# Byte masks cast and transposed by DMA, in a two-layer graph attention kernel

### Which function is being tuned?

```python
def layer0(h, adj, beta):
    norm2 = jnp.linalg.norm(h, axis=1, keepdims=True)
    cos = beta * (h @ h.T) / (norm2 @ norm2.T + 1e-7)
    P = softmax(cos + (1.0 - adj) * -1e9, axis=1)
    return P @ h

def layer1(h, adj, ff0_w, ff1_w, attn_w, g1, b1, g2, b2):      # two heads
    x_norm = ln(h, g1, b1)
    mask = (adj > 0) | eye
    for i in range(2):
        hi = x_norm @ ff0_w[i].T
        e = leaky_relu((hi @ attn_w[i, :c])[:, None] + (hi @ attn_w[i, c:])[None, :])
        att = softmax(where(mask, e, -9e15), axis=1) @ hi + h
        h_next += elu(ln(att, g2, b2) @ ff1_w[i].T) / 2
    return h_next

h = maximum(layernorm(x), 0);  x = x + layer0(h, adj, beta)
h = maximum(layernorm(x), 0);  x = x + layer1(h, adj, ...)
```

### Which lines change?

GpSimd issues transfers that cast `adj` from float32 to bytes in memory, eight for each block of 512 rows, two blocks ahead. The byte matrix is then read as 16-bit elements, each of two neighbouring keys, and a transposing transfer issued by SyncE writes the mask of a turn into SBUF, in both layers; the mask of one key tile is every second byte. The rows of `x`, `x1`, `h1` and the output are taken in the matching order. The mask transposes of TensorE, the mask copies of ScalarE, the stores of masks and the loads of `adj` into SBUF go. Scores of a pair of key tiles lie in two neighbouring PSUM banks, and one exponential takes 1024 columns. ScalarE makes the high halves of all pairs (before: one in four, VectorE the rest), and the values follow six key tiles behind. The loads and stores of the first layer's epilogue move from GpSimd's queue to SyncE's.

```diff
-GJ = 4
-SLOTS = 2
-UNR = GJ * SLOTS
-LAG = (7, 2)
+UNR = 8
...
-    mask_d = nc.dram_tensor("mask_scratch", [NB * NQ, P, UNR * BLK], U8, kind="Internal").ap()
+    PPB = TPB // 2
+    PPT = UNR // 2
...
+    NCAST = 4
+    CC = N // NCAST
...
+    adj_rows = adj.rearrange("(c p w) n -> c p w n", p=P, w=2)
+
+    adj8_d = nc.dram_tensor("adj8_scratch", [N, N // 2], U16, kind="Internal").ap()
+    adj8_rows = adj8_d.bitcast(U8).rearrange("(c w p) n -> c p w n", p=P, w=2)
...
-        adj_sb = sb("adj_sb", [P, SLOTS, TPB, GJ * P])
-        m_sb = sb("m_sb", [P, MBUF * UNR * BLK], U8)
+        m_sb = sb("m_sb", [P, MBUF * PPT * BLK], U16)
...
-        maskT = ctx.enter_context(nc.psum_tensor("maskT", [P, 2, 2 * BLK], BF16))
-        acc = pb("acc", [P, 4, BLK])
+        acc = pb("acc", [P, 6, BLK])
...
-        scores = acc[:, 0:2, :]
+        scores = acc[:, 0:4, :].rearrange("p (s h) n -> p s (h n)", s=2)
...
-        def mask_pair(q, pair):
-            return m_sb[:, ds((q % MBUF) * (UNR * BLK) + pair * 2 * BLK, 2 * BLK)]
+        m_8 = m_sb[:].bitcast(U8)
+
+        def mask_pair(q, r):
+            return m_8[:, ds((q % MBUF) * (UNR * BLK) + r * 2 * BLK, 2 * BLK)].rearrange("p (n w) -> p w n", w=2)
 
         def mask_at(q, u):
-            return m_sb[:, ds((q % MBUF) * (UNR * BLK) + u * BLK, BLK)]
+            return mask_pair(q, u // 2)[:, u % 2, :]
...
+            def load_mask(b, q):
+                sp.dma_start_transpose(
+                    m_sb[:, ds((q % MBUF) * (PPT * BLK), PPT * BLK)].rearrange("p (c n) -> p c n", c=PPT),
+                    adj8_d[ds(b * BLK, BLK), ds(q * (PPT * P), PPT * P)]).then_inc(mask_in, 16)
...
+            sp.wait_ge(cast_first[0], 2 * 16)
+            load_mask(0, 0)
...
+            def load_rows(n):
+
+                if n > 1:
+                    sp.wait_ge(x1_out, (n - 1) * 16)
+                    sp.wait_ge(h1_done, n - 1)
+                sp.dma_start(xb[:].rearrange("p (c w) d -> p c (w d)", w=2),
+                             x_t[:, (n - 1) * PPB:n * PPB, :]).then_inc(x_blk_in, 16)
...
+            for b in range(NB):
+                if b:
+                    sp.wait_ge(cast_in[b % 2], (2 * NCAST) * 16 * ((b + 1) // 2))
+                for q in range(NQ):
+                    if b == 0 and q < MBUF:
+                        continue
+                    if b == 0 and q % 2 == 0:
+                        sp.wait_ge(cast_first[q // 2], 2 * 16)
+                    sp.wait_ge(pw_made, (b * NQ + q - 1) * PPT + 1)
+                    load_mask(b, q)
+                    if b and q == 0:
+                        load_rows(b)
+                    if b and q == 4:
+                        store_x1(b)
+                    if b and q == 5:
+                        store_h1(b)
...
+            def next_mask(b, q):
+                sp.wait_ge(p_made, b * NT + (q - 1) * UNR + 1 + S1 // 2)
+                load_mask(b, q)
...
+            def cast_rows(blk, i, s):
+                for c in range(PPB * blk, PPB * (blk + 1)):
+                    pool.dma_start(adj8_rows[c, :, :, i * CC:(i + 1) * CC],
+                                   adj_rows[c, :, :, i * CC:(i + 1) * CC]).then_inc(s, 16)
+
+            def cast_block(blk):
+                for i in range(NCAST):
+                    cast_rows(blk, i, cast_in[blk % 2])
+
+            for i in range(NCAST):
+                cast_rows(0, i, cast_first[i])
+            cast_block(1)
...
-                pool.dma_start(xb[:], x_t[:, ds(blk * TPB, TPB), :]).then_inc(x_blk_in, 16)
                 pool.wait_ge(rl_done, n)
+                if blk + 2 < NB:
+                    cast_block(blk + 2)
                 chain(pool.tensor_tensor(ta0[:], oc[:, 0:TPB, 0:D], bc(rl[:, 0:TPB], TPB), ALU.mult))
                 pool.wait_ge(x_blk_in, n * 16)
-                link(pool.tensor_tensor(xb[:], ta0[:], xb[:], ALU.add), x1_done, n, True)
-                pool.dma_start(x1_t[:, ds(blk * TPB, TPB), :], xb[:]).then_inc(x1_out, 16)
+                link(pool.tensor_tensor(xb[:], ta0[:], xb[:], ALU.add), x1_done, n)
...
-            def last_high_weights(pair, first):
+            def high_weights(pair, r, first):
 
                 act.wait_ge(pw_made, pair + 1)
                 if not first:
                     act.wait_ge(pv_done, 2 * (pair - PRING) + 2)
-                act.copy(p_16[:, PRING - 1, 0, :], e_sb[:, EBUF - 1, :]).then_inc(phi_made, 1)
+                act.copy(p_16[:, r, 0, :], e_sb[:, r, :]).then_inc(phi_made, 1)
...
             def turn0(b, q, first=False, after=None):
-                for u in range(UNR):
-                    s = b * NT + q * UNR + u
-                    if u == 0 and not first and not (is_zero(b, q - 1)):
-                        act.wait_ge(mask_out, (b * NQ + q - 1) * 16)
-                        act.wait_ge(pw_made, b * (NT // 2) + (q - 1) * (UNR // 2))
-                    if u == 2 and not is_zero(b, q):
-                        act.wait_ge(mcopy_done, b * (NT // 2) + q * (UNR // 2))
-                        store_mask(b * NQ + q - 1, q + NQ - 1)
-                    pair = b * (NT // 2) + q * (UNR // 2) + u // 2
-                    if u % 2:
-                        act.wait_ge(mask_done, s + 1)
-                        act.copy(mask_pair(q, u // 2), maskT[:, u // 2 % 2, :]).then_inc(mcopy_done, 1)
-                    elif not first:
+                for r in range(PPT):
+                    pair = b * (NT // 2) + q * PPT + r
+                    if not first:
                         act.wait_ge(p_made, pair - EBUF + 1)
-                    act.wait_ge(scores_done, s + 1)
-                    act.activation(e_sb[:, u // 2 % EBUF, (u % 2) * BLK:(u % 2 + 1) * BLK], scores[:, u % 2, :], ACT.Exp,
+                    act.wait_ge(scores_done, pair + 1)
+                    act.activation(e_sb[:, r, :], scores[:, r % 2, :], ACT.Exp,
                                    bias=beta_n[:, 0:1], scale=beta_s[:, 0:1]).then_inc(exp_done, 1)
-                    if u == 1 and not is_zero(b, q):
-                        last_high_weights(pair - 1, is_zero(b, q - 1))
-                    if u == LAG[0] - 1 and after:
+                    if not (first and r == 0):
+                        high_weights(pair - 1, (r - 1) % PRING, first or (is_zero(b, q - 1) and r == 0))
+                    if r == PPT - 1 and after:
                         after()
...
             def turn0(b, q, first=False):
-                for r in range(UNR // 2):
-                    pair = b * (NT // 2) + q * (UNR // 2) + r
-                    e = e_sb[:, r % EBUF, :]
-                    dve.wait_ge(exp_done, 2 * pair + 2)
-                    dve.wait_ge(mcopy_done, pair + 1)
-                    dve.tensor_tensor(e, e, mask_pair(q, r), ALU.mult).then_inc(pw_made, 1)
+                dve.wait_ge(mask_in, (b * NQ + q + 1) * 16)
+                for r in range(PPT):
+                    pair = b * (NT // 2) + q * PPT + r
+                    dve.wait_ge(exp_done, pair + 1)
+                    dve.tensor_tensor(e_sb[:, r, :].rearrange("p (w n) -> p w n", w=2),
+                                      e_sb[:, r, :].rearrange("p (w n) -> p w n", w=2), mask_pair(q, r), ALU.mult)\
+                        .then_inc(pw_made, 1)
                     if not (first and r == 0):
                         low_weights(pair - 1, r - 1)
-                    if r == UNR // 2 - 1:
-                        continue
-                    if not first:
-                        dve.wait_ge(pv_done, 2 * (pair - PRING) + 2)
-                    dve.wait_ge(pw_made, pair + 1)
-                    dve.tensor_copy(p_16[:, r % PRING, 0, :], e).then_inc(phi_made, 1)
...
-            def mask_T(b, q, u):
-
-
-                slot, j = u // GJ, u % GJ
-                if j == 0:
-                    pe.wait_ge(adj_in[slot], (b * NQ + q + 1) * 16)
-                if u % 2 == 0 and not (is_first(b, q) and u < 4):
-
-                    pe.wait_ge(mcopy_done, b * (NT // 2) + q * (UNR // 2) + u // 2 - 1)
-                for t in range(TPB):
-                    upper = adj_sb[:, slot, t, j * P:(j + 1) * P].bitcast(BF16)[:, 1::2]
-                    ins = pe.transpose(maskT[:, u // 2 % 2, (u % 2) * BLK + t * P:(u % 2) * BLK + (t + 1) * P], upper,
-                                       ident_b[:])
-                ins.then_inc(mask_done, 1)
-
-            def scores_of(b, q, u):
-                keys = ds((q * UNR + u) * P, P)
+            def scores_of(b, q, r):
                 rows = ds(b * BLK, BLK)
-                if is_first(b, q) and u < 2:
+                if is_first(b, q) and r < 2:
                     pe.wait_ge(lo_done, 2 * NCH)
                 else:
-                    pe.wait_ge(exp_done, b * NT + q * UNR + u - 1)
-                for i, (kk, rr) in enumerate(((xT_hi, xT_hi), (xT_hi, xT_lo), (xT_lo, xT_hi))):
-                    ins = pe.matmul(scores[:, u % 2, :], kk[:, keys], rr[:, rows], start=(i == 0), stop=(i == 2))
```

(133 more changed lines are left out.)

### What did one profiled run look like?

The page is one execution under the profiler, slowest core; times in us unless marked ns, Lnnn a source line. Parts: engine busy times, 40 slices in busy tenths (PEclk is TensorE's granted clock), DMA queues, the critical chain, the costliest instruction groups (busy, mean ns, idle before and its releaser), DMA issues.

```text
span 3596.4 us, 113494 instructions
## 1 busy us (share of the span) xinstructions
PE 3208.2 (89%) x44812; PEld 2774.4 (77%) x44812; DVE 3287.9 (91%) x4553; ACT 1577.1 (44%) x2159; POOL 703.9 (20%) x585
## 2 busy tenths in 40 slices
PE   3999999999999999999968988899988888888887
PEld 3777777777777777777758888888888888888887
DVE  5999888998889898889979999999999999999997
ACT  6887887877878778778763000000000000000000
POOL 6022201222112222112200212211212211112220
PEclk7999999999999999999989999999999999999998
DMA  3666666666666666666631111111111111111111
GB/s 80 213 206 196 205 198 198 203 197 197 200 199 199 198 198 204 194 198 204 203 94 53 51 43 57 52 57 58 51 48 52 58 57 52 56 44 57 57 46 36
DMA packets 202009, 446.88 MB, mean 124 GB/s; under 512 B 11552, under 2 KB 28576, under 8 KB 201632
## 3 DMA queue, kind: packets, MB, share of 16 engines
q1 hardware_dynamic: 164400, 341.15, 31.3%
q10 hardware_dynamic: 30688, 78.65, 5.9%
q0 software_dynamic: 6544, 21.01, 2.3%
HBM read 361.01 MB, written 79.76 MB: 123 GB/s over the span
## 4 chain that ended last, share of the span: by engine, by line
PE 50%; DVE 30%; issue 15%; ACT 2%; POOL 1%; DVEq 1%; DMA 0%; SPq 0%; ACTq 0%; POOLq 0%
DVE p_sb L950 17%; PE acc L1116 17%; PE acc L1098 14%; PE acc L1086 13%; PE maskT L1074 4%; DVE p_sb L804 3%; DVE p_sb L821 2%; DVE e_sb L813 2%; DVE es L763 1%; DVE oc L962 1%; PE aux L1155 1%; PE aux L1172 1%; ACT e_sb L629 1%; DVE es L766 1%; DVE v_raw L982 1%
## 5 line engine op out<-in xcount | busy, mean ns | idle before, releaser
L1116 PE MATMUL acc<-v,p_sb 128*128 128x129 f16 (+1 forms) x24576 | 1465.0, 221 | 210.5 <-DVE p_sb L950 195.2
L1116 PEld LDWEIGHTS acc<-v,p_sb 128*128 128x128 f16 x24576 | 1434.2, 98 | 239.3 <-DVE p_sb L950 209.5
L950 DVE SCALAR_TENSOR_TENSOR p_sb<-v_raw,xT,m_sb 128x512 f32<-128x512 uint8 (+2 forms) x2048 | 1509.9, 809 | 54.0 <-PE acc L1116 52.5
L1098 PEld LDWEIGHTS acc<-v_raw,p_sb 128*128 128x128 f16 x12288 | 787.8, 98 | 313.0 <-issue 67.2
L1098 PE MATMUL acc<-v_raw,p_sb 128*128 128x129 f16 (+1 forms) x12288 | 881.0, 220 | 48.9 <-DVE p_sb L804 42.6
L629 ACT ACTIVATE e_sb<-acc,beta_n,beta_s 128x512 f32<-128x512 f32 x1024 | 801.9, 785 | 248.5 <-PE acc L1086 247.1
L1086 PE MATMUL acc<-xT 128*128 (+1 forms) x3072 | 835.9, 381 | 1.2 <-ACT e_sb L629 1.2
L813 DVE TENSOR_TENSOR e_sb<-e_sb,m_sb 128x1024 f32<-128x1024 f32 x512 | 650.9, 1271 | 180.2 <-ACT e_sb L629 171.4
L804 DVE TENSOR_TENSOR p_sb<-e_sb,p_sb 128x1024 f16<-128x1024 f32 x512 | 657.6, 1284 | 0.0
L625 ACT CAST m_sb<-maskT 128x1024 uint8<-128x1024 bf16 (+1 forms) x512 | 518.5, 1013 | 63.5 <-PE maskT L1074 29.4
L1074 PE MATMUL maskT<-ident_b,adj_sb 128*128 128x128 bf16 x4096 | 397.2, 220 | 34.9 <-issue 34.9
(11 more groups left out here) (148 smaller groups left out, 1270.1 us busy)
## 6 DMA issues: line engine op xcount, KB each, us to landing
adj_sb<-in_adj_dram SPq DMA_DIRECT2D x256, 1024.0 KB, 5.4
mask_scratch<-m_sb ACTq DMA_DIRECT2D x128, 512.0 KB, 3.0
m_sb<-mask_scratch SPq DMA_DIRECT2D x128, 512.0 KB, 3.3
v_raw<-w_scratch ACTq DMA_DIRECT2D x14, 512.0 KB, 4.9
v<-in_x_dram SPq DMA_DIRECT2D x8, 512.0 KB, 3.6
xb<-in_x_dram POOLq DMA_DIRECT2D x16, 256.0 KB, 5.7
x_scratch<-xb POOLq DMA_DIRECT2D x16, 256.0 KB, 4.3
h_scratch<-hb POOLq DMA_DIRECT2D x16, 256.0 KB, 2.8
```

The source lines that it names most:

```text
L950: ins = dve.scalar_tensor_tensor(out=p_sb[:, u % PRING, k, :], in0=v0_flat[:, ds((b % 2) * KB + k * BLK, BLK)], scalar=cpk[:, k, ds(jt, 1) ...
L1098: ins = pe.matmul(acc0(t), weights[:, wh, t * P:(t + 1) * P], v0[:, ds((q * UNR + u) * (2 * VP) + vh * VP, VW)], start=(first and t % 2 == ...
L1116: ins = pe.matmul(acc1(k, t), p_w[:, u % PRING, k, t * P:(t + 1) * P, wh], v1_16[:, ds(jt * (2 * HW) + (2 * k + vh) * HL, VW)], start=(fir ...
```

### How long did it take before?

| | us |
|---|---|
| time, median of 3 (lowest to highest) | 3595.21 (3594.55 to 3595.65) |
| the profiled execution: time, span | 3598.01, 3596.4 |
| busy over the span: TensorE, VectorE, ScalarE, GpSimd | 3208.2, 3287.9, 1577.1, 703.9 |
| first layer, 1000 to 1400 us: TensorE, VectorE, ScalarE, GpSimd | 378.55, 354.30, 318.53, 70.33 |
| second layer, 2100 to 2500 us: TensorE, VectorE, ScalarE, GpSimd | 355.46, 384.76, 14.42, 71.17 |

### What was expected?

TensorE was taken to bound the first layer, VectorE and TensorE in step the second. The terms summed as 3595 - 244 (mask transposes) + 25 (waits) = 3376 us, in a range of 3325 to 3570.

### Faster or slower?

The kernel now needs 10.2% more time.

| | before | after |
|---|---|---|
| time, median of 4 (us) | 3594.88 | 3960.37 |
| span of the profiled execution (us) | 3596.4 | 3956.6 |
| first mask product of VectorE (us) | 87.6 | 140.4 |
| first to last mask product, the first layer (us) | 1740.9 | 1997.4 |
| last mask product to the end (us) | 1767.9 | 1818.8 |

The changed kernel is slower: ratio 1.1021, 95% interval 1.1002 to 1.1040. The differences of the last three rows, 52.8 + 256.5 + 50.9, make up the 360.2 us between the two spans. Most of it lies in the first layer.

What follows compares the result with a forecast made beforehand.

Steps and rivals of the forecast that it cites:

- The step that failed: First-layer transfers: loading adj, 51.6% of the transfer engines, about 57 us, must fit a 95 us block along with the transposes.
- The rival that the prediction named: First-layer transfers: casts or transposes at half rate make a block about 120 us, time 3760 us; chance of slower 0.25.
- The gain in the first layer: TensorE loses eight mask transposes a pair, about 0.48 us; a block 15.3 us, sixteen blocks 244 us.
- 25 us for waits: First layer: some 25 us taken off the gain for waits between three nearly full engines and for the block boundary.
- TensorE still set the pace: First layer: TensorE still bounds at 2.95 us a pair, with VectorE at about 2.6 us.
- reading every second byte: Mask read at every second byte, priced at nothing in the second layer; first-layer mask product kept at 1.271 us a pair.
- the slack: GpSimd before the first epilogue product: eight casting transfers, 6.9 us of issues, fit in 9.06 us of slack.
- its work and its bound: Second layer: work unchanged, VectorE and TensorE in step as the bound; no time added.

### Why was the prediction wrong?

The forecast was a gain of 219 us, to 3376 us, with 3570 as the upper bound; the kernel took 3960.37, 10.2% more than before. The parts of the 584 us between forecast and time: 438 us that went with the casts in the first layer, 53 us at the start, 51 us in the second layer, and 37 us by which the gain was priced too high. They make 579.

**The main cause.** In each of 14 blocks GpSimd issues eight casts of `adj` at once (the burst). For about 46 us the transfer engines are full, and a mask transpose issued in that time lands after 42.3 us instead of 5.5. VectorE then waits 30.5 us for it, and the whole pipeline with it: 425.9 us in all. With these casts left out the wait was zero, the first layer 438.3 us shorter and the time 3517.49 us; with the same casts issued one by one, three pairs of key tiles apart, the wait was 37.8 us and the kernel took 3535.69 us, 0.9838 of the time before.

**The step that failed.** The prediction checked the transfers by their sum alone: "Loading adj took 51.6% of the transfer engines, about 57 us of a block, and must now fit a block of 95 us along with the transposes." It asked whether the traffic fits on average, and it does: the burst takes about 46 us of a 129.7 us block, and with the casts issued one by one the traffic fits at 73% of the engines' time. It did not ask when a transpose must land, so the wait for a late mask stood in its sum at nothing; it measured 425.9 us. With two mask buffers, SyncE may issue a transpose only once the mask before last is used up, about one turn ahead. A turn is some 12 us (1559.1 us for 128 turns with the casts left out), and in the block shown the lead was 11.8 us (42.3 us to land less 30.5 of wait). Anything that delays the transpose for longer stops VectorE. The rival that the prediction named, casts or transposes at half the rate and 3760 us, had the right sign but neither the kind nor the size: the casts ran faster than priced, at 42 us of the 16 engines a block (31.5% of 400 us for three bursts) against the 57 us taken over from the loads of `adj`.

**Why so late.** In these traces the transfer engines take turns between the two queues by packets, not by bytes. While VectorE waited, 1537 packets of the cast (about 1.9 KB written each) went with 1741 of the transpose (about 250 bytes); in ten microseconds inside that wait, 515 went with 517. A transpose has about 2,100 packets of under 512 bytes (537904 for 256 transposes on the page), as many as the eight casts of a burst have (6528 in three bursts), so it ends when the burst ends. Two runs moved this as it should. Masks loaded by plain transfers of 1 KB rows, the same bytes in a quarter of the packets, landed in 16.3 us; casts cut into pieces a quarter as long let a transpose land in 19.2 us, with the same bytes ahead of it. Both fell less than fourfold. An estimate from the queues' shares of the 16 engines, divided by their packets: a cast packet held an engine 0.30 us and a transpose packet 0.03, so the 128 or so turns that a transpose needs on each engine (some 2,050 packets on 16 engines) make 42 us, as measured. With the cast in pieces a turn was 0.10 + 0.03 us, and 128 of them make 16 of the 19.2 us; with plain loads it was 0.30 + 0.06 us, and 32 of them make 11.5 of the 16.3 us. So the packet turn is the larger part of it, and 3 to 5 us stay open. A transpose issued behind the burst also keeps SyncE: the issue alone took 20.05 us in the block shown, against 1.3 to 2.2 us with the casts left out, and whatever SyncE issues next has to wait. Both times overshot their forecasts, 3658 and 3757 us, because a second mask of the block was then late as well.

The Trainium skill states, on the page DMA: Bandwidth & Descriptors, section SWDGE vs HWDGE vs iDMA, that software- and hardware-generated transfers feed different queues inside each transfer engine, between which it goes round-robin. The packet counts of this case agree, 1537 to 1741, and show that a turn was one packet here, of either size. On Advanced Engine Details and Errata, section X-Bar Transpose (TRN2), it says that transposes are as fast as regular transfers. The runs differ, and they decide: in the second layer, where no casts run, a mask took 4.3 us against 3.5 us for the plain load, which is near; behind the burst it took 42.3 against 16.3 us.

**The gain in the first layer** was right in kind and too large. TensorE without its mask transposes was forecast to give 244 us less 25 us for waits. With the casts gone, the first layer ran 1559.1 us against 1740.9 before: 181.8 us instead of 219. TensorE still set the pace as forecast, busy 372 of 400 us in that run. That VectorE's mask product would not suffer from reading every second byte was right: median 1225 ns before and after, and in the second layer 743 and 744 ns. The eight issues on GpSimd took 5.49 us, within the slack as forecast.

**Two terms were missing.** The prediction priced neither the start nor the second layer, which was to keep its work and its bound. The start is 52.8 us longer, since the 16 casts issued at the beginning run beside the loads of `x` and the parameters. The last parameter load lands after 32.6 us instead of 7.6, the loads of `x` in 8.8 us at the median instead of 3.6; SyncE also spends 21.4 us on issuing one transpose with a load of `x` behind it. The chain of waits after, 0 to 150 us:

```profile
7.45 32.62 DMA ln_par<-in_L_gnn_b_dram
...
73.77 21.41 SPq L333
95.23 9.03 DMA v<-in_x_dram
```

With eight of these casts moved behind the preparation, 28.7 us came back. The last parameter load still took 31.3 us in that run, 23.7 longer than before, which is nearly all of the 24.1 us that remained.

The second layer and what leads to it lost 50.9 us, 3 to 4 us at each block's boundary. VectorE's work is the same, 1545.26 and 1546.24 us over the same 15 blocks; what grew is its idle time before forming the weights. Before and after, by what ended it (us, times):

```profile
  PE acc L1116: 52.5, 49
```

```profile
  PE acc L1120: 87.4, 57
  DMA m_sb<-adj_scratch: 15.9, 9
```

So 15.9 us are waits for a transposed mask, in nine of the blocks, and 34.9 us are longer waits for TensorE. With plain loads no wait for a mask was left, and 39.5 of the 50.9 us remained, so the transposes are about a fifth. Over the same 15 blocks TensorE's granted clock is 0.98 before and 0.94 after. Stretches of 6 us at a boundary, first before, then after (busy us and counts of TensorE, its weight loads, VectorE, ScalarE, GpSimd; then the granted clock, the share of the transfer engines and GB/s):

```profile
2390.22:2396.22 6.00, 2.83 (x50) 2.66 (x47) 6.00 (x10) 0.00 (x0) 0.00 (x0) 0.95 0.01 3
2396.22:2402.22 6.00, 5.53 (x72) 5.36 (x71) 2.92 (x5) 1.21 (x4) 0.00 (x0) 0.76 0.29 100
```

```profile
2377.09:2383.09 6.00, 3.23 (x55) 3.06 (x53) 6.00 (x10) 0.00 (x0) 0.00 (x0) 0.98 0.03 6
2383.09:2389.09 6.00, 4.74 (x43) 4.20 (x40) 1.63 (x4) 0.13 (x1) 0.00 (x0) 0.50 0.53 90
```

Both idle for about 3 us; after, the clock then stays at its lower level (0.50, 1.2 GHz) for the next 6 us, and TensorE issues 43 matmuls instead of 72. Whether the lower clock makes these waits, and what makes the pause end otherwise in the changed kernel, wasn't tried and stays open.

### What carries over to other kernels?

Price a transfer by when it must land and by what is in the engines at that moment, not by the share of the engines' time: here 50% use on average hid 46 us at full use, and one mask late by 30 us. Issue bulk traffic that runs beside a just-in-time transfer of small packets in parts shorter than the lead of that transfer; here eight casts spread over a block instead of issued at once gave 425 us. Count packets as well as bytes: here a transpose of some 2,000 packets of 250 bytes went packet for packet with a cast whose packets were eight times as large.

### What did the runs show of the hardware?

A cast of `adj` from float32 to bytes, memory to memory, ran faster than I had priced it: the eight casts of a block read 16.8 MB (8192 x 512 floats) in about 46 us, with a transpose among them. Behind such a burst a transposing transfer took 42.3 us instead of 5.5 without casts, a plain one of the same bytes in packets four times as large 16.3 us against a median of 3.6. TensorE's granted clock followed the stalls. In the kernel after, stretches of a block (columns as in the stretches at a boundary):

```profile
1030.00:1038.00 8.00, 5.55 (x61) 3.82 (x59) 3.07 (x11) 3.34 (x3) 4.42 (x5) 1.00 1.07 112
1038.00:1046.00 8.00, 0.00 (x0) 0.00 (x0) 0.00 (x0) 0.00 (x0) 0.39 (x1) 0.50 1.08 113
...
1062.00:1070.00 8.00, 3.98 (x32) 3.28 (x33) 6.40 (x6) 3.19 (x3) 0.00 (x0) 0.58 0.32 71
1070.00:1078.00 8.00, 8.00 (x93) 5.87 (x91) 7.00 (x15) 6.41 (x6) 2.78 (x2) 1.00 0.02 4
```

It falls from 1.00 to 0.50 (1.2 GHz) while TensorE waits, is 0.58 over the stretch in which work resumes and 1.00 in the next; the mean over 600 to 1000 us is 0.86, and with the casts left out 0.97.
